# Neighbour sums of a graph layer: the edge matrix turned by transposing DMA instead of by TensorE

## What was changed

The turns on TensorE, their PSUM banks and their copies on VectorE and ScalarE are gone. A strip is now a square of 128 x (20 x 128), cleared once by GpSimd so that its padding is zero, and when its five windows are copied, SyncE issues one transposing DMA from it into `adj`, whose rows have become 20 x 128 long. There are three strip buffers; the third is the last tile's place in `adj`, lent until that tile itself is turned. The PSUM banks set free make four window accumulators instead of two. `w_rows` shares the memory of a later stage's weights (`mixer`), and the scratch of the edge keys moves one tile down in `adj`.

```diff
--- before.py
+++ after.py
@@ -229,7 +229,7 @@
         self.past, self.fall, self.worst = sb("past", [P, G]), sb("fall", [P, 1]), sb("worst", [P, 1])
         self.most = sb("most", [1, 1])
 
-        late = adj[:, TILES - 5:, :].rearrange("p t n -> p (t n)")
+        late = adj[:, TILES - 6:TILES - 1, :].rearrange("p t n -> p (t n)")
         taken = 0
 
         def spare(dtype, *shape):
@@ -366,32 +366,32 @@
     return engine.If(engine.value_load(flag[0:1, 0:1], min_val=0, max_val=1) == 1)
 
 
-def neighbour_sums(p, c, A, made_first, ek, adj, x, xn, xn_T, parts, sums, row_size, w_kv):
+def neighbour_sums(p, c, A, made_first, ek, adj, x, xn, xn_T, parts, sums, row_size, w_kv, w_rows):
 
 
 
 
     nc = p.nc
-    BATCHES, RING, JOINED = 4, 3, 2
+    RING, JOINED, SQUARES, ACCS = 3, 2, 3, 4
     HOTS, EVEN_P = JOINED * PER_STRIP, P + P % 2
     NORMS = ((0, 2), (2, CHUNKS))
-    BATCH = TILES // BATCHES
+    BATCHES = 4
     with ExitStack() as scope:
         sb = lambda n, shape, dtype=F32: p.sb(f"nm_{n}", shape, dtype, scope)
         sem = lambda n: p.sem(f"nm_{n}")
-        w_rows = sb("w_rows", [HALF, 2, DIM])
         w_mean = sb("w_mean", [128, KB, 2 * HEADS0])
         inverse_size = sb("inverse_size", [HALF, 2])
         w = sb("w", [128, KB, 2 * HALF])
         order_i, order = sb("order_i", [128, EVEN_P], I16), sb("order", [128, EVEN_P], BF16)
         key_order_i, key_order = sb("key_order_i", [128, TILES, WINDOW], I16), sb("key_order", [128, KEYS], BF16)
-        ident = sb("ident", [P, P], F16)
         hot_a = sb("hot_a", [128, RING, HOTS, EVEN_P], BF16)
         hot_key = sb("hot_key", [128, RING, HOTS, KEYS], BF16)
-        adj_T = sb("adj_T", [P, 2, TILES, P], F16)
+        squares = sb("adj_T", [128, SQUARES - 1, TILES, 128], F16)
+        lent = adj[:, TILES - 1, :].rearrange("p (b a) -> p b a", a=128)
+        square = lambda t: squares[:, t % SQUARES] if t % SQUARES < SQUARES - 1 else lent
         mean, var, half, std = (sb(n, [P, TILES]) for n in ("mean", "var", "half", "std"))
         banks = p.ps("nm_banks", [128, 8, 512], scope=scope)
-        acc, turned, total, projected = banks[:P, 0:2], banks[:P, 2:4].bitcast(F16), banks[:, 4:6], banks[:P, 6:8]
+        acc, total, projected = banks[:P, 0:ACCS], banks[:, 4:6], banks[:P, 6:8]
         norm_turned = banks[:, 0:4]
         ek.banks(banks[:, 4], banks[:, 5])
@@ -403,7 +403,7 @@
         projected_ready, high_ready, low_ready = sem("projected_ready"), sem("high_ready"), sem("low_ready")
         made, ordered, hot_ready, hot_used = sem("made"), sem("ordered"), sem("hot_ready"), sem("hot_used")
         keys_ready = sem("keys_ready")
-        window_kept, turn_ready, turn_kept = sem("window_kept"), sem("turn_ready"), [sem("even_turn_kept"), sem("odd_turn_kept")]
+        window_kept, blanked, square_turned = sem("window_kept"), sem("blanked"), [sem(f"square_turned{u}") for u in range(SQUARES)]
         total_ready, total_kept = sem("total_ready"), sem("total_kept")
         chain = Chain(sem("chain"))
         with nc.Block() as block:
@@ -420,6 +420,14 @@
                 sp.dma_start(w_kv[:, :, DIM:], A["wv_T"].rearrange("(k p) n -> p k n", p=128)).then_inc(kv_loaded, 16)
                 sp.wait_ge(w_loaded, 32)
                 sp.wait_ge(kv_loaded, 32)
+                sp.wait_ge(blanked, 1)
+                for t in range(TILES):
+                    sp.wait_ge(window_kept, (t + 1) * PER_TILE)
+                    if t == TILES - 1:
+                        sp.wait_ge(total_ready, TILES - 2)
+                        sp.wait_ge(square_turned[SQUARES - 1], 16 * (TILES // SQUARES))
+                    sp.dma_start_transpose(adj[:, t, :].rearrange("p (b a) -> p b a", a=128),
+                                           square(t).rearrange("p b a -> p (b a)")).then_inc(square_turned[t % SQUARES], 16)
 
             @block.gpsimd
             def _(pool):
@@ -427,6 +435,8 @@
                 ek.pool_first(pool)
                 nc.gpsimd.iota(order_i[:], [[1, EVEN_P]], base=0, channel_multiplier=0)
                 nc.gpsimd.iota(key_order_i[:], [[1, TILES], [TILES, WINDOW]], base=0, channel_multiplier=0).then_inc(made, 1)
+                nc.gpsimd.memset(squares[:], 0.0)
+                nc.gpsimd.memset(lent, 0.0).then_inc(blanked, 1)
                 ek.pool(pool)
                 pool.wait_ge(normed, TILES)
                 nc.gpsimd.memset(parts[:, :, :, HALF:HALF + 1], 1.0).then_inc(made, 1)
@@ -444,13 +454,6 @@
                                                        numbers[:].rearrange("p (m two) -> p m two", two=2).unsqueeze(1).broadcast_to(every),
                                                        found[:, at, :].unsqueeze(2).broadcast_to(every), ALU.is_equal)
                     last.then_inc(hot_ready, 1)
-
-                def keep_turned(t, j):
-                    n = t * BATCHES + j
-                    dve.wait_ge(turn_ready, n + 1)
-                    nc.vector.tensor_copy(adj[:P, t, j * BATCH * P:(j + 1) * BATCH * P].rearrange("p (b a) -> p b a", b=BATCH),
-                                          turned[:, n % 2, 0:BATCH * 128].rearrange("p (b a) -> p b a", b=BATCH)[:, :, 0:P]
-                                          ).then_inc(turn_kept[n % 2], 1)
 
                 def keep_low(t):
                     dve.wait_ge(high_ready, t + 1)
@@ -542,13 +545,9 @@
                         ek.vector_last(dve)
                     for w_ in range(i * JOINED, (i + 1) * JOINED):
                         t, j = w_ // PER_TILE - 1, w_ % PER_TILE - 2
-                        if t >= 0 and j in (1, 2):
-                            keep_turned(t, 2 * j - 1)
                         if t >= 1 and j == 0:
                             keep_total(t - 1)
                 keep_total(TILES - 2)
-                for j in (1, 3):
-                    keep_turned(TILES - 1, j)
                 keep_total(TILES - 1)
 
                 dve.wait_ge(kv_loaded, 32)
@@ -564,12 +563,12 @@
             @block.tensor
             def _(pe):
                 def build(w_):
-                    if w_ >= 2:
-                        pe.wait_ge(window_kept, w_ - 1)
+                    if w_ >= ACCS:
+                        pe.wait_ge(window_kept, w_ - ACCS + 1)
                     i, first = w_ // JOINED, w_ % JOINED * PER_STRIP
                     pe.wait_ge(hot_ready, i + 1)
                     for s in range(PER_STRIP):
-                        last = nc.tensor.matmul(acc[:, w_ % 2, s * KEYS:(s + 1) * KEYS], hot_a[:, i % RING, first + s, 0:P],
+                        last = nc.tensor.matmul(acc[:, w_ % ACCS, s * KEYS:(s + 1) * KEYS], hot_a[:, i % RING, first + s, 0:P],
                                                 hot_key[:, i % RING, first + s, :], start=True, stop=True)
                     last.then_inc(hot_used, 1)
 
@@ -580,20 +579,12 @@
                         if t >= 2:
                             pe.wait_ge(total_kept, t - 1)
                     for b in range(j * BATCHES, (j + 1) * BATCHES):
-                        nc.tensor.matmul(total[:P, t % 2, 0:HALF + 1], adj_T[:, t % 2, b, :], parts[:, b, 0, 0:HALF + 1],
+                        nc.tensor.matmul(total[:P, t % 2, 0:HALF + 1], square(t)[:P, b, 0:P], parts[:, b, 0, 0:HALF + 1],
                                          start=(b == 0), stop=False, skip_group_check=True)
-                        last = nc.tensor.matmul(total[:P, t % 2, 0:HALF], adj_T[:, t % 2, b, :], parts[:, b, 0, HALF + 1:],
+                        last = nc.tensor.matmul(total[:P, t % 2, 0:HALF], square(t)[:P, b, 0:P], parts[:, b, 0, HALF + 1:],
                                                 start=False, stop=(b == TILES - 1), skip_group_check=True)
                     if j == PER_TILE - 1:
                         last.then_inc(total_ready, 1)
-
-                def turn(t, j):
-                    i = t * BATCHES + j
-                    if i >= 2:
-                        pe.wait_ge(turn_kept[i % 2], i // 2)
-                    for b in range(j * BATCH, (j + 1) * BATCH):
-                        last = nc.tensor.transpose(turned[:, i % 2, (b % BATCH) * 128:(b % BATCH) * 128 + P], adj_T[:, t % 2, b, :], ident[:])
-                    last.then_inc(turn_ready, 1)
 
                 def project(t):
                     pe.wait_ge(copied, t + 1)
@@ -639,22 +630,18 @@
                             pe.wait_ge(low_ready, TILES)
                             pe.wait_ge(made, 2)
                         sum_sources(t, j)
-                        if j < BATCHES:
-                            turn(t, j)
                 for j in range(PER_TILE):
                     sum_sources(TILES - 1, j)
-                    if j < BATCHES:
-                        turn(TILES - 1, j)
-
-                for kept in turn_kept:
-                    pe.wait_ge(kept, TILES * BATCHES // 2)
+
                 for b in range(TILES):
                     n = TILES + b
                     pe.wait_ge(total_kept, n - 1)
```

(35 more changed lines are left out.)

## The computation

```python
def _sage(x, src, dst, W_l, b_l, W_r):
    msg_sum = jax.ops.segment_sum(x[src], dst, num_segments=N_NODES)
    cnt = jax.ops.segment_sum(jnp.ones((src.shape[0],), x.dtype), dst, num_segments=N_NODES)
    aggr = msg_sum / jnp.maximum(cnt, 1.0)[:, None]
    return aggr @ W_l.T + b_l + x @ W_r.T
h_fwd = _sage(x, src, dst, W_l_f, b_l_f, W_r_f)
h_bwd = _sage(x, dst, src, W_l_b, b_l_b, W_r_b)
...
xn = _layernorm(x, axis=-1)
x = x + _L0_gnn_ref(xn, edge_index, ...) + _L0_mix_ref(xn[None], ...)[0]
x = x + _L0_ffn_ref(_layernorm(x, axis=-1)[None], ...)[0]
xn = _layernorm(x, axis=-1)
x = x + _L1_gnn_ref(xn, edge_index, edge_attr_256, ...) + _L1_mix_ref(xn[None], ...)[0]
x = x + _L1_ffn_ref(_layernorm(x, axis=-1)[None], ...)[0]
```

## The kernel as it stood

| | us |
|---|---|
| time, median of 3 runs (1298.63 to 1305.17) | 1300.94 |
| the profiled execution's span | 1301.4 |
| stretch of the strips and the first sum, 58.8 to 176.4 us | 117.60 |
| in it, busy: PE / weight loads / VectorE / ScalarE / GpSimd | 105.41 / 102.28 / 85.20 / 84.18 / 0.00 |
| in it, the 100 window copies of ScalarE (L669) | 60.0 |
| in it, granted clock of TensorE and GB/s of the DMA queues | 1.00 and 2 |
| stretch of the second sum, 176.4 to 223.3 us | 46.90 |
| in it, busy: PE / VectorE / ScalarE | 46.76 / 8.20 / 0.00 |

### Profiler output for the unedited kernel

One profiled execution on the slowest core, in us unless ns is written; L12 is line 12 of the kernel. 1 busy time (PEld: TensorE's weight loads), 2 busy tenths in 40 slices (PEclk: granted clock), 3 DMA queues, 4 the chain that ended last, 5 costly groups with the idle time before them and its releaser, 6 DMA issues. The chain is left out here.

```text
span 1301.4 us, 22093 instructions
## 1 busy us (share of the span) xinstructions
PE 1130.5 (87%) x7723; PEld 910.6 (70%) x7723; DVE 652.2 (50%) x1632; ACT 470.6 (36%) x984; POOL 486.2 (37%) x530
## 2 busy tenths in 40 slices
PE   2788898998726888888999999999999889959997
PEld 2688898466526777667788888888877645548886
DVE  5877731577772432654455555544366422153332
ACT  2477720433214443543344333334343242341110
POOL 3000000203005776017776766777575000013442
PEclk9899999998857999899999999999999889978999
DMA  6000000500165332946666666666573095356551
GB/s 136 2 2 2 2 2 3 125 4 2 41 218 187 100 99 73 215 122 186 189 192 188 183 189 179 195 191 197 163 217 105 2 316 162 115 150 214 169 186 35
DMA packets 97270, 164.51 MB, mean 126 GB/s; under 512 B 15633, under 2 KB 59309, under 8 KB 96901
## 3 DMA queue, kind: packets, MB, share of 16 engines
q1 hardware_dynamic: 71669, 89.64, 23.2%
q0 software_dynamic: 25488, 73.38, 19.3%
HBM read 137.35 MB, written 27.62 MB: 127 GB/s over the span
## 5 line engine op out<-in xcount | busy, mean ns | idle before, releaser
L2450 POOL DMA_INDIRECT em_gathered<-edge_table,el_which x313 | 301.9, 964 | 120.0 <-issue 77.1
L2130 PE MATMUL em_projected<-em_w,em_attr 128*128 128x256 f32 x1188 | 268.6, 383 | 0.0
L2130 PEld LDWEIGHTS em_projected<-em_w,em_attr 128*128 128x128 f32 x1188 | 227.3, 192 | 33.5 <-DVE em_hidden L2546 1.1
L2546 DVE TENSOR_TENSOR em_hidden<-em_projected,em_gathered 128x512 f32<-128x512 f32 x149 | 102.7, 689 | 191.2 <-PE em_projected L2130 111.8
L2571 ACT ACTIVATE em_hidden<-em_hidden 128x512 f32<-128x512 f32 (+1 forms) x157 | 98.4, 628 | 244.1 <-DVE em_hidden L2546 243.1
L2983 PE MATMUL oe_banks<-oe_wd,xn_T 128*128 x432 | 98.7, 382 | 0.0
L2897 POOL DMA_INDIRECT oe_hidden<-oe_table,oo_node x27 | 26.0, 965 | 172.8 <-DVE oo_node L1703 122.7
L2983 PEld LDWEIGHTS oe_banks<-oe_wd,xn_T 128*128 128x128 f32 x432 | 81.0, 192 | 10.1
L2926 PE MATMUL oe_banks<-xn_T,oe_w 128*128 128x500 f32 x160 | 71.5, 598 | 1.1 <-DMA oe_b<-in_ffn_b_T 1.1
L669 ACT ACTIVATE nm_adj_T<-nm_banks 125x500 f16<-125x500 f32 x100 | 60.0, 604 | 22.9 <-PE nm_banks L572 19.9
L1386 POOL IOTA el_up_i<- 20x40 int32 x1 | 0.2, 162 | 179.9 <-POOLq L747 179.9
(11 more groups left out here) (523 smaller groups left out, 2286.0 us busy)
## 6 DMA issues: line engine op xcount, KB each, us to landing
em_attr<-in_edge_attr_sets SPq DMA_DIRECT2D x156, 256.0 KB, 3.7
oe_table<-state SPq DMA_DIRECT2D x20, 448.0 KB
oe_wd<-in_ffn_Wd SPq DMA_DIRECT2D x8, 1024.0 KB, 11.7
em_gathered<-edge_table,el_which POOLq DMA_INDIRECT x313, 3.6
mx_w<-in_ffn_w SPq DMA_DIRECT2D x16, 256.0 KB
state<-in_x SPq DMA_DIRECT2D x5, 448.0 KB
state<-in_x SPq DMA_DIRECT2D x1, 2240.0 KB
mx_xn_rows<-state SPq DMA_DIRECT2D x1, 2240.0 KB
```

Source lines behind the costliest of these rows:

```text
L2130: last = nc.tensor.matmul(into[:, n * DIM:(n + 1) * DIM], attr[:, i % ATTR_RING, (n * KB + f) * 128:(n * KB + f + 1) * 128], w[:, f, :], s ...
L2450: nc.gpsimd.indirect_dma_start(out=gathered[:, n % GATHERED, :], out_offset=None, in_=edge.table, in_offset=bass.IndirectOffsetOnAxis(ap=l ...
L2546: nc.vector.tensor_tensor(pair_slots(k), ahead[:, 0:width, :], gathered[:, at:at + width, :], ALU.add).then_inc(pre_ready, 1)
```

## A guess before measuring

TensorE was taken to bound the stretch from 58.8 to 176.4 us: 75.4 us of matmuls, 8 of handshake and 2 for the last strip make about 85 instead of 117.6, so about 1269 us, range 1257 to 1360.

## Measured

The edit saved 2.6% of the run time.

The changed kernel takes 1268.14 us in the median (1265.08 to 1271.12, 4 runs), against 1299.79 us before (4 runs); the ratio is 0.9736, with a 95% interval of 0.9708 to 0.9764. The prediction was 1269 us in a range of 1257 to 1360.

The account below looks back on a forecast made before the run.

Parts of the forecast that it names:

- 400 turns at 58 ns, 23.2 us of TensorE: In the stretch from 58.8 to 176.4 us, taking out the 400 turns saves TensorE 23.2 us.
- TensorE's waits fall from 19 to 8 us, because four accumulators loosen the handshake: In that stretch, TensorE's 19 us of handshakes with the engines copying out of PSUM shrink to 8 with four accumulators.
- VectorE, with 75.2 us of work, ends together with TensorE: In that stretch, VectorE's one-hot builds (37.8 and 31.6 us) and 20 kept totals make 75.2 us, against TensorE's 75.4.
- The stretch takes 85 us (75.4 of matmuls, 8 of waits, 2 for the last strip), and all of its gain reaches the end: Strips and first sum take about 85 us instead of 117.6; the 32 us pass whole to the kernel's end.
- A strip is turned in 3.0 us at 217 GB/s, hidden while that is under about 4 us: Transposing DMA of a 655 KB strip takes 3.0 us; one is needed every 4 us, up to 5.7 costs nothing.
- The other side, 256-byte pieces at 67 ns each, 10.7 us a strip and about 1400 us: Transposing DMA pays 67 ns per 256-byte piece, 214 us for 20 strips, time about 1400 us; slower given chance 0.33.

## Review

### Why the time was right, and where the steps missed

The main cause: the 400 turns on TensorE and the 80 copies behind them were taken out of a stretch that TensorE bounds, and that stretch fell from 117.6 to 80.7 us. Of the 36.9 us, 23.2 are the turns' own time on TensorE: with only the turns put back, into banks that nobody copies, the stretch was 103.9 us and the kernel took 1288.78 us. The other 13.7 us (117.6 less 103.9) go with the 80 copies and the waits around them: TensorE stood idle for 12.2 us of the stretch before, and for 1.3 us with only the turns put back. That part is a difference between two kernels; of what else differs between them, four accumulators in the kernel before gained nothing (1301.25 us), and before the change ScalarE's waits in front of its window copies that the trace explains, 19.9 us, were for TensorE's windows and not for a strip buffer.

- *400 turns at 58 ns, 23.2 us of TensorE.* Right: 103.9 less 80.7 us is 23.2.
- *TensorE's waits fall from 19 to 8 us, because four accumulators loosen the handshake.* This step failed in its cause, and its size was a little low: 13.7 us went, not 11. Two accumulators in the changed kernel gave a stretch of 81.1 us and 1267.55 us; four in the kernel before gave 117.2 us and 1301.25 us, a ratio of 1.0007 (0.9980 to 1.0033). What TensorE waited for was not a window's bank: in the kernel before with four accumulators it still stood 11.0 us until VectorE had built the next one-hot matrices, and with the turns but no copies that wait was 0.0. In VectorE's program the waits for turned batches and their copies stood between the builds. The profile before had it in the open: what ended TensorE's waits in front of its windows was VectorE's build (11.0 us) and not ScalarE's copy (0.6 us), while VectorE in turn stood 31.7 us for turned batches. Whether it was the 19.4 us of copies or the standing in line that delayed the builds was not tried; with the turns put back without copies VectorE still stood 31.6 us, for finished sums, and no build came late.
- *VectorE, with 75.2 us of work, ends together with TensorE.* It did not: VectorE was busy for 67.5 of 80.7 us, TensorE for 79.4, and TensorE's windows never waited for VectorE's builds. The durations added up were right (37.9 and 31.6 us for the builds), but the records of successive builds overlap: one of 0.81 us was followed by the next after 0.72 us.
- *The stretch takes 85 us (75.4 of matmuls, 8 of waits, 2 for the last strip), and all of its gain reaches the end.* The gain was larger and did not all arrive. The stretch took 80.7 us, 5.3 above the 75.4. Elsewhere 4.9 us were lost: 1.9 ahead of the stretch, where GpSimd's clearing of the strip buffers held up VectorE (with one buffer less to clear, the first window came at 58.9 us, as before); 1.1 in the second sum, 0.8 of them waiting for the last strip to land (2 us had been forecast, as part of the stretch); and 1.9 behind, where nothing had been changed. That last part took between 1071.7 and 1082.1 us in the profiled executions of kernels that leave it alone, so its 1.9 us are scatter. The total of 32 us was met because a stretch forecast 4.3 us too long stood against losses that were not forecast: that the time came within a microsecond of 1269 is luck, that the kernel gained some 30 us is not.
- *A strip is turned in 3.0 us at 217 GB/s, hidden while that is under about 4 us.* Nearly right: with 17 of the 20 strips turned twice, so that one transposition stood right behind the other, 194 GB/s were moved, 3.4 us a strip, against one strip in 4.0 us (80.7 / 20) in the changed kernel. With half of each strip left out the queues' share fell from 0.97 to 0.52 and the stretch stayed at 80.6 us, so the transposition costs nothing where it stands, but it has only about 0.6 us a strip to spare. The Trainium skill, page "Advanced Engine Details and Errata", section "X-Bar Transpose (TRN2)", expects 350 to 400 GB/s of such a transfer. The run with 17 strips turned twice measured 194, and the measurement decides; whether the queues or SyncE's issuing, 3.04 to 3.92 us for each transposition there, was the limit was not separated.
- *The other side, 256-byte pieces at 67 ns each, 10.7 us a strip and about 1400 us.* The pieces are as said, 253 bytes on average, but by the same reckoning one took 24.8 ns. The 67 ns were the mean of packets of 1250 bytes on average, and that price did not carry over to packets a fifth as long.
- *Three strip buffers*, which the sum had no term for, are worth 8.3 us of the stretch: with two it took 89.0 us and the kernel 1276.73 us, since ScalarE then waited 16.8 us for transpositions still reading the strip, which land 5.5 us after their issue in the median while a strip takes 4.0 us.

### What to carry to other kernels

Where an engine waits for another, read which of its neighbour's instructions ended the wait, and then what that neighbour did in front of it: here more banks for the wrong hand-over gained nothing, while taking the turned batches' copies out of the neighbours' programs gave TensorE 13.7 us beside the 23.2 us of its own turns. A transfer whose queues are nearly full (0.97 here) need not set the pace; halve it to see whether it does, double it to see what is left, and give it as many buffers as its landing time needs. Clear as few bytes as possible at a kernel's start; clearing behind the first hand-overs of VectorE and GpSimd might cost nothing, but that placement was not tried here.

### What the runs showed of the hardware

VectorE's `TENSOR_SCALAR` on 125 x 4 fp32 elements took 0.35 us without GpSimd's clearings, 4.66 us with a clearing of 4.35 us and 6.83 us with two of 4.35 and 2.22 us, and with clearings it ended within 0.03 us of the last one. Even the 0.35 us ended 0.02 us after a GpSimd `IOTA` that had begun ahead of it; a later `TENSOR_SCALAR` on 125 x 4 elements took 0.17 us. The Trainium skill, page "SBUF — State Buffer", section "SBUF: two separate sides", says that GpSimd and those VectorE instructions that run in a two-port mode share a pair of ports, which the instruction that starts first holds to its end while the other engine is blocked. The durations agree with that; whether this `TENSOR_SCALAR` ran in such a mode, no row tells. The second clearing, which began at 6.61 us, came ahead of the operation that was waiting since 2.03 us.

SyncE's queue was taken for 3.0 to 3.8 us by each transposing DMA of 655 KB, out of the 4.0 us of a strip, and for 1.33 us by one of half that size.
